# The attention layers' batch of logits: finished on POOL instead of DVE, former and running maxima from one scan, transpose half a step later

### Which function is being tuned?

```python
for k in range(3):
    xl = x @ Wl[k] + bl[k]
    xr = x @ Wr[k] + br[k]
    ef = ea2 @ We[k]
    m = leaky_relu(xl[src2] + xr[dst2] + ef, 0.2)
    logit = m @ att[k]
    alpha = segment_softmax(logit, dst2, n)      # max, exp, sum over the edges of one dst
    out = segment_sum(xl[src2] * alpha[:, None], dst2) + b_out[k]
    h = out + x
    ...                                          # layer norm
    x = relu(h)
```

### What was edited?

The finishing of a batch's logits moves from DVE to POOL, which does it between its wait for a ring place and the gathers of the batch's successor's last super, with its own counting semaphore `s_pool`. `att` is scaled by 0.8 once a layer (and the small dot products by 0.2/0.8), so that the finish needs plain additions in place of scale-and-add. The reset row, the own-row maxima and the tiles' maxima are interleaved in pairs, so that one scan of 8 elements gives the maximum before and after each super; a max, an add and a max of 4 elements fall away. PE transposes a batch's logits in step 4b+5 after the pre-activation, where it did so in step 4b+4 after the weighted sum.

```diff
@@ POOL, in supers(): before the gathers of the last super of a batch @@
                         pool.sem_inc(s_pass, 1)
+                        if c % BAT == BAT - 1 and c > BAT:
+                            finished_logits(i, b - 1)
                         if c % BAT == BAT - 1 and (i is not None or b + 1 < BATCHES):
@@ POOL, new function (settled(): wait for its own instructions so far) @@
+                def finished_logits(i, b):
+                    at = span(i, 2 * SLOTS, UN * b, UN)
+                    pool.wait_ge(s_st, lin(i, 2 * SLOTS, COLS * k + NT + UN * (b + 1)))
+                    pool.sem_inc(s_pass, 1)
+                    u0 = UN * b % (2 * SLOTS)
+                    for lo, hi in ((0, 3), (3, 6), (6, 8)) if u0 == 16 else ((0, 8),):
...
+                        r = Rt[:, span(i, 2 * SLOTS, UN * b + lo, hi - lo)]
+                        F.step(pool.tensor_tensor(r, r, al, ALU.add))
+                    settled()
+                    F.step(pool.tensor_tensor(Rt[:, at], Rt[:, at], Eat[:, at], ALU.add))
+                    settled()
+                    F.step(pool.tensor_copy(lp[:, 0:GT], Rt[:, at]))
+                    settled()
+                    F.step(pool.tensor_tensor(lrest, Rt[:, at], lp[:, 0:GT], ALU.subtract))
+                    settled()
+                    F.step(pool.tensor_copy(lp[:, GT:2 * GT], lrest))
+                    settled()
+                    pool.tensor_tensor(lp[:, 2 * GT:3 * GT], lrest, lp[:, GT:2 * GT], ALU.subtract).then_inc(s_lp, 1)
@@ PE, step() @@
                     if c < NSUP:
                         preactivation(i, c)
+                    if c % BAT == 1 and 0 <= b < BATCHES:
+                        transposed_logits(i, b)
                     if c >= LAG:
                         weighted_sum(i, c - LAG)
-                    b = c // BAT - 1
                     if 0 <= b < BATCHES:
-                        if c % BAT == 0:
-                            transposed_logits(i, b)
                         if c % BAT == 1:
                             masked_logits(i, b)
@@ DVE @@
-                def finished_logits(i, b):
...
-                        do(v.scalar_tensor_tensor(r, r, 1.0 - SLOPE, al, ALU.mult, ALU.add))
-                    settle()
-                    do(v.tensor_tensor(Rt[:, at], Rt[:, at], Eat[:, at], ALU.add))
-                    settle()
-                    split([lp[:, GT * p:GT * p + GT] for p in range(3)], Rt[:, at], lrest, s_lp)
@@ DVE, running_maxima() @@
-                        do(v.tensor_reduce(Ms[:, span(i, SLOTS, BAT * b + 2 * m, 2)], ...
+                        do(v.tensor_reduce(hold[:, span(i, SLOTS, BAT * b + 2 * m, 2), 1], ...
                     settle()
-                    do(v.tensor_tensor(Ms[:, at], Ms[:, at], Lf[:, at], ALU.max))
-                    settle()
-                    do(v.tensor_tensor_scan(Mrun[:, at1], reset[:, at], Ms[:, at], Mrun[:, span(i, SLOTS, BAT * b, 1)], ALU.add, ALU.max))
+                    do(v.tensor_tensor_scan(peaks[:, span(i, 2 * SLOTS, 2 * BAT * b + 1, 2 * BAT)], resets[:, at2], held[:, at2],
+                                            peaks[:, span(i, 2 * SLOTS, 2 * BAT * b, 1)], ALU.add, ALU.max))
                     settle()
...
-                    do(v.tensor_tensor(pv, Mrun[:, at], reset[:, at], ALU.add))
-                    settle()
-                    do(v.tensor_tensor(pv, pv, Lf[:, at], ALU.max))
-                    settle()
-                    v.tensor_tensor(Af[:, at], pv, Mrun[:, at1], ALU.subtract).then_inc(s_as, 1)
+                    v.tensor_tensor(Af[:, at], peak[:, at, 0], peak[:, at, 1], ALU.subtract).then_inc(s_as, 1)
@@ DVE, once a layer @@
+                do(v.tensor_scalar(att, att, 1.0 - SLOPE, None, ALU.mult))
```

More of the change, by code:

```diff
@@ L34 @@
 HS = 257
-STEPS_IN_BODY = 47
+STEPS_IN_BODY = 21
 XW = D + 4
@@ L225, in build @@
         Rt, Wt, Wn = RW[:, 3084:3084 + COLS], RW[:, 3270:3270 + TILES], RW[:, 3446:3446 + TILES]
[L226 to L230, removed]
+        peaks, held = RW[:, 3622:3623 + 2 * NSUP], RW[:, 3799:3799 + 2 * NSUP]
+        pairs = lambda r: r.rearrange("p (s t) -> p s t", t=2)
+        peak, hold = pairs(peaks[:, 1:1 + 2 * NSUP]), pairs(held)
+        lp, lrest = RW[:, 3976:3988].bitcast(BF16), RW[:, 3988:3996]
+        mp, mrest = RW[:, 3996:4002].bitcast(BF16), RW[:, 4002:4006]
+        lpT = RW[:, 4006:4070].bitcast(BF16)
         eaT = RW[:, 4096:4096 + TILES // 4 * 64].bitcast(BF16)
@@ L250, in build @@
         first = sb("first", [P, 4, NSUP])
-        reset, later, Ms = first[:, 0, :], first[:, 1, :], first[:, 2, :]
+        resets = first[:, 0:2, :].rearrange("p a s -> p (a s)")
+        reset, later, Af = pairs(resets)[:, :, 0], first[:, 2, :], first[:, 3, :]
         Lal = sb("Lal", [P, COLS])
@@ L380, in build @@
         s_pass = sem("s_pass")
+        s_pool = sem("s_pool")
         s_g = [sem(f"s_g{q}") for q in range(SLOTS)]
@@ L640, in _, with settled @@
                 scatter(i, True)
+            F = Steps(pool, s_pool)
+            def settled():
+                F.settle()
+                pool.sem_inc(s_pass, 1)
             def gathers(k, table):
+                def finished_logits(i, b):
+                    at = span(i, 2 * SLOTS, UN * b, UN)
+                    pool.wait_ge(s_st, lin(i, 2 * SLOTS, COLS * k + NT + UN * (b + 1)))
+                    pool.sem_inc(s_pass, 1)
+                    u0 = UN * b % (2 * SLOTS)
+                    for lo, hi in ((0, 3), (3, 6), (6, 8)) if u0 == 16 else ((0, 8),):
+                        if u0 < 16:
+                            al = XRT[:, XW * u0:XW * (u0 + UN)].rearrange("p (t d) -> p t d", d=XW)[:, :, D]
+                        else:
+                            region, r0 = ((XRT, XW * 16), (RW, 1536), (RB, 0))[lo // 3]
+                            al = region[:, r0:r0 + XW * (hi - lo)].rearrange("p (t d) -> p t d", d=XW)[:, :, D]
+                        r = Rt[:, span(i, 2 * SLOTS, UN * b + lo, hi - lo)]
[10 more added lines that the diff above has]
+                    pool.tensor_tensor(lp[:, 2 * GT:3 * GT], lrest, lp[:, GT:2 * GT], ALU.subtract).then_inc(s_lp, 1)
                 def indices(i, b, at):
@@ L669, in gathers @@
                 supers(None, 0, SLOTS)
-                with pool.Fori(0, LOOPS) as i:
+                with pool.Fori(0, LOOPS) as i, F.loop(i, LOOPS, 17):
                     supers(i, SLOTS, SLOTS)
                 supers(None, TAIL, NSUP - TAIL)
+                finished_logits(None, BATCHES - 1)
             for k in range(3):
@@ L992, in step @@
                 def step(i, c):
+                    b = c // BAT - 1
                     if c < NSUP:
                         preactivation(i, c)
+                    if c % BAT == 1 and 0 <= b < BATCHES:
+                        transposed_logits(i, b)
                     if c >= LAG:
                         weighted_sum(i, c - LAG)
-                    b = c // BAT - 1
                     if 0 <= b < BATCHES:
-                        if c % BAT == 0:
-                            transposed_logits(i, b)
                         if c % BAT == 1:
@@ L1363, in _ @@
             v.tensor_scalar(gneg[:, :, :], gneg[:, :, :], -BIG, None, ALU.mult).then_inc(s_nidx, 1)
-            do(v.memset(reset[:, 0:1], 1.0))
+            do(v.memset(first[:, :, :], 1.0))
+            settle()
+            do(v.memset(pairs(resets)[:, :, 1], 0.0))
             do(v.tensor_tensor(reset[:, 1:NSUP], nidx[:, 1:NSUP], nidx[:, 0:NSUP - 1], ALU.not_equal))
@@ L1391, in own_logits @@
                 do(v.scalar_tensor_tensor(Eat, slots[:, :, 3], sm[:, 93:94], Eat, ALU.mult, ALU.add))
-                do(v.scalar_tensor_tensor(own, own, 1.0 - SLOPE, xlx[:, :, D], ALU.mult, ALU.add))
+                do(v.tensor_tensor(own, own, xlx[:, :, D], ALU.add))
                 settle()
@@ L1397, in own_logits @@
                 settle()
-                do(v.tensor_reduce(Lf, tmp880.rearrange("p n s -> p s n"), AX.X, ALU.max))
+                own_max = hold[:, :, 0]
+                do(v.tensor_reduce(own_max, tmp880.rearrange("p n s -> p s n"), AX.X, ALU.max))
                 settle()
-                do(v.tensor_tensor(Lf, Lf, later, ALU.add))
-                do(v.memset(Mrun[:, 0:1], -BIG))
+                do(v.tensor_tensor(own_max, own_max, later, ALU.add))
+                do(v.memset(peaks[:, 0:1], -BIG))
                 settle()
@@ L1455, in running_maxima @@
                 def running_maxima(i, b):
-                    at, at1 = span(i, SLOTS, BAT * b, BAT), span(i, SLOTS, BAT * b + 1, BAT)
+                    at, at2 = span(i, SLOTS, BAT * b, BAT), span(i, 2 * SLOTS, 2 * BAT * b, 2 * BAT)
                     for m in range(2):
                         dve.wait_ge(s_mx, lin(i, 2 * SLOTS // BAT, 2 * (BATCHES * k + b) + m + 1))
-                        do(v.tensor_reduce(Ms[:, span(i, SLOTS, BAT * b + 2 * m, 2)], bank(3 + m).rearrange("p (s t) -> p s t", s=2), AX.X, ALU.max))
```

(14 more changed lines are left out.)

### What does the profiler show before the change?

The page is one execution under the profiler, slowest core; times in us unless marked ns, Lnnn a source line. Parts: engine busy times, 40 slices in busy tenths (PEclk is TensorE's granted clock), DMA queues, the critical chain, the costliest instruction groups (busy, mean ns, idle before and its releaser), DMA issues.

```text
span 4219.0 us, 51019 instructions
## 1 busy us (share of the span) xinstructions
PE 3282.4 (78%) x12714; PEld 1833.7 (43%) x12848; DVE 2298.2 (54%) x5644; ACT 1068.3 (25%) x2453; POOL 868.7 (21%) x922
## 2 busy tenths in 40 slices
PE   5106669996799997799955999995559992998998
PEld 2003325554355553355533444442336542664444
DVE  5116688887688886888871000004566327653233
ACT  0005523333033331133321111111246402650000
POOL 5770024441244431344412000001000000000000
PEclk9659989998899998999986999997879996998899
DMA  3010034442244431344426888884210102000000
GB/s 74 2 33 0 0 112 115 108 109 65 65 115 109 108 91 48 108 109 110 107 59 226 321 308 307 307 305 137 96 51 1 47 3 93 1 28 23 20 30 34
DMA packets 145472, 420.26 MB, mean 100 GB/s; under 512 B 19361, under 2 KB 24200, under 8 KB 144521
## 3 DMA queue, kind: packets, MB, share of 16 engines
q1 hardware_dynamic: 93385, 262.69, 17.0%
q0 software_dynamic: 51760, 152.37, 13.8%
q10 hardware_dynamic: 144, 3.28, 0.2%
HBM read 387.91 MB, written 30.19 MB: 99 GB/s over the span
## 4 chain that ended last, share of the span: by engine, by line
PE 38%; DVE 10%; issue 6%; ACT 2%; DMA 1%; POOL 1%; DVEq 0%; POOLq 0%; SPq 0%; ACTq 0%; PEldq 0%
PE PS L1122 9%; PE PS L1201 5%; PE PS L1138 4%; PE PS L1238 3%; PE PS L1245 3%; PE PS L988 3%; DVE RO L1794 2%; PE PS L950 2%; ACT RB L896 2%; PE PS L1211 2%; DVE RB L1819 1%; DVE RO L1781 1%; DVE RO L1813 1%; PE PS L954 1%; PE PS L1096 1%
## 5 line engine op out<-in xcount | busy, mean ns | idle before, releaser
L665 POOL DMA_INDIRECT XRT<-xl_d,idxr x423 | 436.5, 1032 | 474.7 <-PE PS L988 375.7
L950 PE MATMUL PS<-XRT,RO 128*128 x1521 | 428.0, 389 | 51.6 <-issue 38.0
L1201 PE MATMUL PS<-RA,RB 128*128 128x257 f32 x1600 | 401.3, 395 | 59.6 <-DVE RB L1819 55.3
L988 PE MATMUL PS<-XRT,RW 128*128 128x257 f32 x1692 | 407.9, 382 | 23.3 <-DVE RA L1491 19.4
L988 PEld LDWEIGHTS PS<-XRT,RW 128*128 128x128 f32 x1692 | 317.4, 190 | 137.8 <-issue 64.4
L1201 PEld LDWEIGHTS PS<-RA,RB 128*128 128x128 f32 x1600 | 288.5, 191 | 172.2 <-DVE RB L1819 99.9
L1738 DVE TENSOR_TENSOR RA<-XRT,PS 128x512 f32<-128x512 f32 x54 | 37.1, 688 | 413.9 <-ACT XRT L833 413.9
L1419 DVE SCALAR_TENSOR_TENSOR RW<-RW,RB 128x512 f32<-128x512 f32 x396 | 261.6, 685 | 0.0
L1491 DVE SCALAR_TENSOR_TENSOR RA<-RA,RW,PS 128x514 f32 x264 | 198.0, 750 | 98.8 <-PE PS L988 84.5
L950 PEld LDWEIGHTS PS<-XRT,RO 128*128 (+1 forms) x1584 | 147.5, 99 | 202.6 <-issue 61.7
L776 ACT ACTIVATE RW<-RW 128x128 f32<-128x128 f32 x528 | 230.4, 483 | 0.6 <-ACT RW L770 0.2
(11 more groups left out here) (318 smaller groups left out, 4797.6 us busy)
## 6 DMA issues: line engine op xcount, KB each, us to landing
XRT<-in_L_ffn_w_down SPq DMA_DIRECT2D x27, 2048.0 KB, 12.1
RW<-in_L_ffn_w_gate SPq DMA_DIRECT2D x14, 2048.0 KB, 8.5
RW<-in_L_ffn_w_up SPq DMA_DIRECT2D x14, 2048.0 KB, 13.2
RA<-in_L_ffn_w_gate SPq DMA_DIRECT2D x13, 2048.0 KB, 8.8
RA<-in_L_ffn_w_up SPq DMA_DIRECT2D x13, 2048.0 KB, 13.4
XRT<-m_d SPq DMA_DIRECT2D x16, 640.0 KB, 9.0
RW<-in_L_ffn_W SPq DMA_DIRECT2D x16, 512.0 KB, 4.6
xl_d<-RA SPq DMA_DIRECT2D x6, 1290.0 KB, 6.2
```

Of the source, the lines that this page charges most:

```text
L665: pool.indirect_dma_start(ring[u % (2 * SLOTS)], None, table, bass.IndirectOffsetOnAxis(ap=index, axis=0)).then_inc(s_g[c % SLOTS], 16)
L950: mmul(b, onehots(i, t, 1), xr3f[:, bass.ds(n * (3 * D) + part * D, D)], start=(part == 0), stop=False)
L988: last = mmul(bank(5 + half, HS), wring[:, t % 4, :], ring[t % (2 * SLOTS)][:, HS * half:HS * half + HS], start=(j == 0), stop=(j == 1))
L1201: last = mmul(bank(4 * (g % 2) + j, C + 1), wts[c % 3][:, j * P:j * P + P], hx4[:, s, h, :], start=(s == 0), stop=(s == NT - 1))
```

### How fast was the old version?

| | before |
|---|---|
| median of 3 runs | 4218.74 us (4217.95 to 4226.67) |
| the profiled execution, its own time | 4220.87 us |
| its span | 4219.0 us |
| busy PE / DVE / ACT / POOL | 3282.4 / 2298.2 / 1068.3 / 868.7 us |
| first and last merge of the three layers (DVE line 1491) | 618.8 and 2172.7 us |
| granted TensorE clock, mean of the execution | 0.907 |

### Did it help?

Change in run time: -1.6%.

| | before | after |
|---|---|---|
| median | 4220.84 us (4217.95 to 4226.67, 4 runs) | 4153.98 us (4152.48 to 4154.24, 4 runs) |
| ratio | 1 | 0.9839, 95% interval 0.9822 to 0.9856 |
| profiled span | 4219.0 us | 4151.9 us |
| granted TensorE clock, mean | 0.907 | 0.909 |

The account below looks back on a forecast made before the run. PE was taken as the scarcer engine, its idle time of about 93 us bounding the gain; 70 of the 77 us at the transpose were counted as gone, a little lost again, giving 4150 us, range 4115 to 4190.

Parts of the forecast that it names:

- The sum: Of the 77 us at PE's transpose, 70 us counted as gone, a little lost again to other waits: 4150 us.
- the wait at the transpose: PE's transpose of a batch's logits: most of PE's 31 us idle a layer, 77 us over the 66 batches.
- The two numbers, 60.9 and 16.0: Idle us of the logits' transpose on PE: 60.9 on DVE's last split, 16.0 more on issue.
- 1.9 us less on DVE: DVE per batch: the finish's 1.3 us and three small maxima operations of about 0.2 us each fall away.
- The sentence that DVE's restart at each round no longer delays the chain: DVE's loop: its restart at each round would no longer delay the logits' chain; no size was given.
- its idle time, 93 us: PE's work does not shrink, so the gain is bounded by about 31 us a layer, 93 us in all.
- six dependent small operations on POOL: The finish on POOL: an estimated 0.4 us each with its wait, 2.5 us, for which POOL has room.
- the way to a slower kernel that was named: Late gathers, POOL operations over 0.8 us each, PE waiting over 1 us longer a batch: near 4285 us; slower, chance 0.07.
- the later transpose gives PE slack: PE's transpose half a step later, behind a pre-activation: parts can come 2 to 3 us later before PE waits.
- three small operations less on DVE: The operations that leave DVE's maxima: about 0.2 us each, part of some 1.9 us less per batch.

### Why was the prediction right, and what it had wrong?

The main cause of the 66.9 us is a stall of DVE at the return of its loop, and what stands behind it. DVE stood still for 2.4 us at each of the 15 returns before (36.2 us by the rows of the line that follows), then had the batch's finish to do, and PE waited for both: the batches over a return took 21.5 us on average, the others about 18.1. The change shortened these 15 batches by 48.6 us in two ways. In 10 of them, the first and third layer's, the stall went away altogether (35.9 us). In the 5 of the second layer it stayed (2.4 to 2.7 us), but nothing of a batch's finish stands behind it on DVE any more, so a return costs 1.1 us and not 3.7 (12.7 us). With DVE's rounds written out as straight code and nothing else changed, the kernel before took 4147.62 us, less than the change's 4153.98; that made the stall's cost plain, though 16.3 us of it came in batches without a return, likely since its waits no longer go through registers. The change with the rounds written out took 4140.48 us, 7.1 us less, and its batches were no shorter (1119.8 us for the 63 distances, against 1118.2): take the loop's returns away, and the new order gains nothing inside the batches.

The stall is DVE getting its instructions anew. In the kernel before, 26 packets of some 8.2 KB came over the instruction queue q14 in 15 batches of the second layer, two of them inside the stall looked at; in the first layer after the change, which doesn't stall, one came in 15 batches. All nine kernels with DVE's loops show this, and in their totals each 5 stalls more come with some 25 packets more: 82 with 5 stalls, 107 to 109 with 10, 130 to 132 with 15. (The two kernels with the rounds written out have no stall and 76 and 78 packets, but their code is longer, so they don't lie on that line. That the queue is DVE's shows there too: only DVE's code was written out, and the kernel before went from 131 packets to 78, while the other instruction queue kept its 52.) The Trainium skill, Runtime: NRT & Kernel Launch, section "Instruction fetch mechanics", says that a taken branch to code outside the present window of two pages has to fetch it before the engine goes on. The stalls and the packets agree with that rule; that the window has two pages no run here shows. The 16 KiB blocks that the page states fit the other instruction queue, q8 (52 packets, 0.85 MB, in every kernel), and not this one (131 packets, 1.07 MB).

Both the length of a round and its place decide which layers stall. DVE's round was 378 to 383 instructions long in the trace before and stalled in all three layers; after the change it was 319 to 325 long and stalled in one. Where work was put on DVE again, more layers stalled: two with 333 to 343 instructions a round, three with 359 to 365. At one length the place decides: with 17 harmless instructions ahead of the loops the first layer began to stall as well, 108 packets and 4163.81 us.

Point by point:

- The time. 4150 us was forecast, within 4115 to 4190, and 4153.98 was measured. The sum said 70 us and the gain was 66.9, but it was not made of what the sum said.
- That PE's idle time is mostly the wait at the transpose, 77 us over 66 batches. This step failed. The two numbers, 60.9 and 16.0, added PE's matmul and the weight loader. The matmul's own wait was 26.7 us, in 18 of 66 batches. Another 20.3 us of idle time lay behind the transposes (0.8 us and more at a return), where the row didn't look. After the change the two are 0.2 and 6.3 us. The 77 us were close to the true gain by chance.
- That the gain comes in every batch, from 1.9 us less on DVE and a later transpose. This failed. The 48 batches without a return gained 0.16 us each, 7.6 us in all. The sentence that DVE's restart at each round no longer delays the chain was the one that carried the gain, and it had no price; nor did it say that the restart itself could go.
- That PE's work stays, so its idle time, 93 us, bounds the gain. Held: PE is busy 3277.8 us against 3282.4. Between the first and the last scan of the second layer its idle time fell from 25 to 11 us.
- That six dependent small operations on POOL take 2.5 us and POOL has room. Held: 2.7 us, done 2.9 us before PE needs them; PE's matmuls waited 0.2 us for POOL in all, so the way to a slower kernel that was named, with PE waiting for POOL, didn't open.
- That the later transpose gives PE slack before it must wait for the parts. The place matters, for another reason. With the transpose back at its old place and all else new, the kernel took 4201.81 us, though PE hardly stood ahead of the transpose (9.1 us in all): it stood 0.75 us behind it in nearly each batch. Its sequencer couldn't read the next group number before the parts had come; POOL's came about 0.3 us before the transpose, where DVE's had come over 1 us before it in plain batches, and one short matmul doesn't cover that read. With the read ahead of the wait, 42.6 us of the 47.8 came back, so the slack itself is worth 5.3 us at most.
- That three small operations less on DVE are worth 0.2 us each. Their time is so, but not all of it reaches PE: put back alone they cost 29.1 us, where 0.6 us in 66 batches would be 39.6. A plain batch took 0.31 us longer, through a merge that frees PE's accumulators late, and the returns 10.0 us in all, with stalls in two layers and not in one (109 packets).
- The parts do not add up. The late transpose alone gave 8 us; with the finish on DVE the change is 41.2 us slower, without the late transpose 47.8 us, with the old maxima 29.1 us. Each run without a part also changes the round's length and with it the stalls, or (the late transpose) uncovers the read.

What stays open: how much of the 35.9 us would have gone had the code happened to lie elsewhere, and what exact length and place make a loop stall. Of the 10.9 us outside the batches, 8.0 lie between the layers; what shortened that stretch was not tested. It isn't the stall: with DVE's rounds written out and the old order it is still 178.1 and 178.2 us long, with the new one 174.1 and 173.7.

### What carries over to other kernels?

Compare the iterations of a loop with each other before pricing an average: when the one that crosses the return is longer, look for an "issue" gap on each engine there, on those that aren't the bottleneck too, and for packets of the instruction queue in that stretch of time. Here such a stall came and went with the length and place of the code, so a gain or loss of a per cent after an edit to a loop's body may be the code's place and not the edit; write one loop out as straight code to tell. Read registers for the next step ahead of a semaphore wait that may be tight, not behind it, and don't add a wait of PE's matmul to that of its weight loader.

### What did the runs show of the hardware?

- A return of DVE's loop stalled for 2.2 to 2.9 us or not at all, alike at all 5 returns of a layer, and differently for the same round of code in three layers. A layer that stalled fetched 25 to 27 packets of 8.2 KB in 15 batches, some 5 for each return; a layer that didn't fetched 0 or 1.
- Rounds of 359 and more instructions in DVE's trace stalled in all three layers, rounds of 333 to 343 in two, rounds of 319 to 325 in one or two, by the code's place.
- 17 instructions of one column each, run once ahead of the loops, cost the kernel 9.8 us by moving the code: five more returns stalled (5.6 us in the first layer), and the second layer's 5 took 7.4 us longer.
- PE stood 0.75 us idle where a value was read into a register behind a semaphore wait that had only one short matmul behind it (0.23 us) and ended about 0.3 us before that matmul; 0.17 us when the read stood ahead, and 0.10 to 0.33 us where the wait had ended over 1 us before.
- Six dependent operations on 128 x 8 elements took 2.7 us on POOL, 0.36 to 0.45 us from one start to the next with the wait, the last one 0.74 us; on DVE the whole finish of a batch took 1.3 us.
